# A graph layer with its stream of atom rows cut into half-size groups, light quads spread out, and three rounds behind the last quad

## The chip, the cores and the metric

One core of one Trainium2 chip runs the whole kernel. The metric is the device time of one execution in microseconds (us). Engines are called PE (matrix), DVE (vector), ACT (scalar), POOL (GpSimd) and SP (the queue that issues plain DMAs).

## The reference, cut to what matters

```
h   = relu(layernorm(x))                       # x: 100000 atoms x 256, f32
W   = (softplus(attr @ Wf1 + bf1) - log2) @ Wf2 + bf2     # 25000 edges, attr 64 wide
msg = (h[dst] @ W_in2f) * W * edge_weight
m   = segment_sum(msg, src, 100000)
out = x + h + (softplus(m @ Wo1 + bo1) - log2) @ Wo2 + bo2
```

Only some 22,000 atoms have an edge. For all others `m` is zero, and the last line adds one constant row (`lone_row`) to `x + h`.

## The kernel before, in words

**Setup.** Up to about 115 us the kernel gives every atom that has an edge a dense slot (`slot_table`), zeros the slots' sums in DRAM, and gathers the first rows of `x[dst]`.

**Main loop.** Two jobs run interleaved in 50 rounds. The *quads*: 49 blocks of 512 edges (`QUADS`). The *stream*: 98 groups (`GROUPS`) of 1024 atom rows (`GA = 8` rows a partition), in which out = x + h + constant row is made. A group is two spans of 512 rows. In a span each partition holds 4 rows that lie side by side in DRAM, 4096 bytes.

The stream's unit of work is a *bank*: 2 rows a partition, 256 atoms, one of the two PSUM banks of `ps_u`. For each bank DVE computes statistics (`stream_stats`, `bn_stats` at L802), ACT normalises twice 256 columns into PSUM (`norm_stream`, L475), PE adds the constant row (`add_lone`, L636), and DVE adds `x` and writes `hs` (`combine`, L978). DVE works on the statistics of round r+1 while it combines round r. A normal round has 8 banks (two groups). Before, two rounds are *light* (`LIGHT`, rounds 12 and 36) and have 4.

In round r quad r is begun (its gathered rows normalised, turned and projected, its filter computed) and quad r-1 is finished: DVE marks edges with the same source (`find_equal`, L947), multiplies (`message`), PE merges equal rows, ACT copies the result to `row_now` (`keep_rows`, L494), DVE writes the target slots (`find_rows`, L963). Engines execute their parts in the order written out in the loop over r.

**POOL** has one chain for all quads. For each it issues, in two halves, two accumulating indirect DMAs into `segment_sums` (`add_rows`, L405), and then up to two gathers of `x[dst]` for later quads (L385) and two look-ups of slots (L395). A pair of adds waits until the pair before it has landed. Gathers end after `GATHER_QUADS` = 44 quads, look-ups after 44. ACT's `keep_rows(q)` and DVE's `find_rows(q)` wait until the adds of quad q-4 have landed (`RN` = 4).

**SP** stores a finished group (`out_rows<-hs`) and then loads the group 4 further on into the same buffer (`xs<-in_x`, `XS = 4`). At group `GROUPS - HS`, which is the first of the last round, it first waits for all adds (`added`), loads the sums of four quads, and only then stores that group and the last.

**Final phase.** For each of 49 quads of sums: PE turns them (`f_turn`, L738), ACT copies, PE multiplies (`f_hide`, L747), ACT and DVE make softplus, PE multiplies (`f_mul`, L760), DVE subtracts a constant row (L1078), and POOL adds the rows to the output with four indirect DMAs (L434). These wait for all stream stores.

Of the kernel before, what the change touches and what calls it, by code (L numbers as in the profile page):

```python
# [13 lines left out]
PAD_EDGES = QUADS * QE  # L14
GA = 8
SPANS = 2
GR = GA * P
GROUPS = -(-ATOMS // GR)
OVERLAP = GROUPS * GR - ATOMS
LATE = 2  # L20
ROUNDS = QUADS + LATE // 2
LIGHT = tuple(QUADS * (2 * i + 1) // (2 * LATE) for i in range(LATE))

# [10 lines left out]
OUT_ROWS = OUT_TRASH + 2 * QE  # L34
XS, HS, XG, RN, EN = 4, 2, 21, 4, 2
GATHER_QUADS = QUADS - 5
AHEAD, LN = 5, 8
# [5 lines left out]
BAND = 32  # L43
assert GROUPS == 2 * QUADS and LOW * HIGH > ATOMS and SUM_ROWS == P * ZERO_STEPS * ZERO_A and HC <= P


def build(nc, x, src_cols, dst_cols, attr_t, weight_cols, w_in, wf1, bf1, wf2, bf2, wo1, bo1, wo2, bo2, out):
# [3 lines left out]
    with ctx:  # L51
# [111 lines left out]

        NS = 2 * GA + JT
        stats = sb("stats", [P, 2, NS, 6])
        st_a = sb("st_a", [P, NS])
        st_b = sb("st_b", [P, NS])
        st_c = sb("st_c", [P, NS])
        st_sum = sb("st_sum", [P, NS])
        st_var = sb("st_var", [P, NS])  # L170
# [96 lines left out]

        def groups_in(r):
            return 1 if r in LIGHT else 2

        def first_group(r):
            return 2 * r - sum(1 for q in LIGHT if q < r)

        def has_bank(r, n):
            return n < 4 * groups_in(r)

        assert first_group(ROUNDS) == GROUPS

        @block.sync
        def _(sp):  # L280
# [18 lines left out]
            load(7, wo2_s[:, :, :], by_chunk(wo2))  # L299
            load_x(0)  # L300
            load_x(1)
            load(8, bf1_c[:, :], bf1)
# [6 lines left out]
            load(6, wo1_s[:, :, :], by_chunk(wo1))  # L309
            load_x(2)  # L310
            load_x(3)
            sp.wait_ge(zero_made, 1)
# [17 lines left out]

            for r in range(ROUNDS):
                for g in range(first_group(r), first_group(r + 1)):
                    if g == GROUPS - HS:
                        sp.wait_ge(added, 16 * TILES)
                        for q in range(4):
                            load_sums(q)
                    sp.wait_ge(part_summed, 4 * (g + 1))
                    if g == 1:
                        sp.wait_ge(out_stored[0], 16)
                    sp.dma_start(group_rows(out, g), by_span(hs[:, g % HS])).then_inc(out_stored[g % HS], 16)  # L340
                    if g + XS < GROUPS:
                        load_x(g + XS)
                    if g == first_group(r) and r + 2 < QUADS:
                        sp.wait_ge(filt1_done, r + 1)
                        load_attr(r + 2)
# [94 lines left out]
        def _(act):  # L440
# [13 lines left out]
            def norm_edges(q):  # L454
                if q:
                    act.wait_ge(transposed, q)
                for j in range(JT):
                    c = 2 * GA + j
                    ins = act.activation(h_rows[:, j], xg[:, q % XG, j], ACT.Relu,  # L459
                                         bias=shift[:, q % 2, c:c + 1], scale=rstd[:, q % 2, c:c + 1])  # L460
                ins.then_inc(edges_normed, 1)

            def norm_stream(q, n):
                g, k = first_group(q) + n // 4, n % KC
                part = 4 * g + n % 4
                if n == 0:
                    act.wait_ge(norm_ready, q + 1)
                if part < KC:
                    act.wait_ge(lone_opened, 1)
                else:  # L470
                    act.wait_ge(part_summed, part - KC + 1)
                for i in range(2):
                    a = 2 * (n % 4) + i
                    c = (n // 4) * GA + a
                    ins = act.activation(ps_u[:, k, bass.ts(i, F)], xs[:, g % XS, a], ACT.Relu,  # L475
                                         bias=shift[:, q % 2, c:c + 1], scale=rstd[:, q % 2, c:c + 1])
                ins.then_inc(stream_normed, 1)
# [41 lines left out]
            for r in range(ROUNDS):  # L519
# [8 lines left out]
                if r < QUADS:  # L528
                    first_exp(r)
                if has_bank(r, 4):  # L530
                    norm_stream(r, 4)
                if r < QUADS:
                    copy_edges(r)
                if has_bank(r, 5):
                    norm_stream(r, 5)
                if r < QUADS:
# [45 lines left out]
        def _(pe):  # L582
# [51 lines left out]
            def add_lone(q, n):  # L634
                pe.wait_ge(stream_normed, 4 * first_group(q) + n + 1)
                pe.matmul(ps_u[:, n % KC], all_ones[:, :], flat(lone_parts[:, :, :]), start=False, stop=True,  # L636
                          skip_group_check=True).then_inc(lone_added, 1)
# [63 lines left out]
            for r in range(ROUNDS + 1):  # L701
# [21 lines left out]
                if 1 <= r <= QUADS:  # L723
                    merge(r - 1, 0)
                if r < ROUNDS and has_bank(r, 4):
                    add_lone(r, 4)
                if 1 <= r <= QUADS:
                    merge(r - 1, 1)
                if r < ROUNDS and has_bank(r, 5):
                    add_lone(r, 5)  # L730
# [20 lines left out]
            def f_mul(q):  # L751
                pe.wait_ge(f_soft, q + 1)
                if q:
                    pe.wait_ge(f_rows, q)
                else:
                    pe.wait_ge(part_summed, 4 * GROUPS)
                rows = ps_u[:, :, :].rearrange("p k (a f) -> p (k a) f", f=F)
# [19 lines left out]
        def _(dve):  # L777
# [19 lines left out]

            def stream_stats(q, h, half):
                g = first_group(q) + h
                dve.wait_ge(x_loaded[g % XS], 16 * (g // XS + 1))  # L800
                for a in range(half * 4, half * 4 + 4):
                    ins = dve.bn_stats(stats[:, q % 2, h * GA + a], xs[:, g % XS, a])  # L802
                if h == 1 and half == 1:
                    ins.then_inc(stats_made, 1)

            def edge_stats(q):
                dve.wait_ge(gathered[q % XG], 64 * (q // XG + 1))
                for j in range(JT):
                    ins = dve.bn_stats(stats[:, q % 2, 2 * GA + j], xg[:, q % XG, j])  # L809
                if groups_in(q) == 1:  # L810
                    ins.then_inc(stats_made, 1)

# [3 lines left out]
            def variance_terms(q):  # L816
                dve.wait_ge(stats_made, q + 1)
                me, mo = stats[:, q % 2, :, 1], stats[:, q % 2, :, 4]
                dve.tensor_tensor(st_a[:, :], me, mo, ALU.subtract).then_inc(small_step, 1)
                dve.tensor_tensor(st_sum[:, :], me, mo, ALU.add)  # L820
                dve.tensor_tensor(st_b[:, :], stats[:, q % 2, :, 2], stats[:, q % 2, :, 5], ALU.add
                                  ).then_inc(small_step, 1)
# [6 lines left out]
            def variance(q):  # L829
                small_done(q, 3)  # L830
                dve.scalar_tensor_tensor(out=st_var[:, :], in0=st_b[:, :], scalar=1.0 / F, in1=st_c[:, :],
                                         op0=ALU.mult, op1=ALU.add).then_inc(var_ready, 1)
# [16 lines left out]
            def norm_4(q):  # L849
                small_done(q, 6)  # L850
                dve.scalar_tensor_tensor(out=shift[:, q % 2], in0=st_sum[:, :], scalar=-0.5, in1=rstd[:, q % 2],
                                         op0=ALU.mult, op1=ALU.mult).then_inc(norm_ready, 1)
# [26 lines left out]
            edge_stats(0)  # L879
            for h in range(2):  # L880
                for half in range(2):
                    stream_stats(0, h, half)
            variance_terms(0)
# [89 lines left out]
            def combine(q, n):  # L973
                g, a = first_group(q) + n // 4, 2 * (n % 4)
                if n % 4 == 0 and g >= HS:
                    dve.wait_ge(out_stored[g % HS], 16 * (g // HS))
                dve.wait_ge(lone_added, 4 * g + n % 4 + 1)
                dve.tensor_tensor(flat(hs[:, g % HS, a:a + 2]), ps_u[:, n % KC], flat(xs[:, g % XS, a:a + 2]), ALU.add  # L978
                                  ).then_inc(part_summed, 1)
# [13 lines left out]
            for r in range(ROUNDS):  # L993
                more, wide = r + 1 < ROUNDS, r + 1 < ROUNDS and groups_in(r + 1) == 2
                if 1 <= r <= QUADS:
                    find_equal(r - 1)
                if more:
                    stream_stats(r + 1, 0, 0)
                    stream_stats(r + 1, 0, 1)
                combine(r, 0)  # L1000
# [7 lines left out]
                if r < QUADS:  # L1008
                    cap_exp(r)
                if wide:  # L1010
                    stream_stats(r + 1, 1, 0)
                if has_bank(r, 4):
                    combine(r, 4)
                if wide:
                    stream_stats(r + 1, 1, 1)
                if more:
                    variance_terms(r + 1)
                    variance_square(r + 1)
                if has_bank(r, 5):
                    combine(r, 5)  # L1020
                if more:
# [111 lines left out]
```

## Time and profile before

| | |
|---|---|
| median of 3 runs | 1414.61 us (1407.45 to 1415.62) |
| the profiled execution | 1415.11 us, its span 1413.3 us |
| DVE busy | 1128.2 us, 80% of the span |
| POOL busy | 1048.0 us, 74% |
| ACT busy | 942.7 us, 67% |
| PE busy | 1218.8 us, 86% |
| DMA | 348.04 MB, mean 246 GB/s |

Times in the rows are microseconds from the span's start. The profiled execution stands 0.5 us above the median. The shares are means over three stages with different limits, so the stages have to be read one by one.

### The profile page before, as it was taken

The page shows a single profiled execution, that of the slowest core. Times are in us where ns is not written, and L with a number is a line of the kernel's source. Part 1 is how long each engine was busy: PE and PEld are TensorE (multiplying, and loading weights), DVE is VectorE, ACT ScalarE, POOL GpSimd, SP SyncE. Part 2 cuts the span into 40 slices and gives each one's busy share as a digit, 9 for nine tenths or more (in the row PEclk, how much of TensorE's full clock was granted, in tenths as well). Part 3 has the DMA queues.
Part 4 walks back from the last instruction along what each step waited for, and adds up shares of the span by engine and source line. Part 5 has one row for each costly group of instructions (what it writes and reads, how often), then busy time and mean ns, then how long its engine had stood idle before and what let it go on. Part 6 is the DMA issues. An engine that isn't in the chain of part 4 may idle for free.

```text
span 1413.3 us, 19159 instructions
## 1 busy us (share of the span) xinstructions
PE 1218.8 (86%) x5619; PEld 831.8 (59%) x5619; DVE 1128.2 (80%) x3437; ACT 942.7 (67%) x1867; POOL 1048.0 (74%) x804
## 2 busy tenths in 40 slices
PE   7878888889888888888888888884599999999993
PEld 2224566666666666666666666663376767666672
DVE  8998999999999999999999999993145545454542
ACT  0005899998999999999998999994243434344340
POOL 8877777777677777777777677754188888888886
PEclk9988999999999999999999999997799999999997
DMA  9999899998999999999998999994578787777765
GB/s 307 363 367 350 267 302 303 307 307 251 301 301 301 304 309 305 300 302 311 302 298 253 304 298 301 301 294 80 165 126 144 130 144 131 144 140 134 143 102 56
DMA packets 168873, 348.04 MB, mean 246 GB/s; under 512 B 20960, under 2 KB 105920, under 8 KB 168768
## 3 DMA queue, kind: packets, MB, share of 16 engines
q1 hardware_dynamic: 96640, 268.78, 55.8%
q0 software_dynamic: 72128, 78.02, 33.3%
q8 instruction: 45, 0.74, 0.2%
q14 instruction: 60, 0.49, 0.1%
HBM read 163.21 MB, written 183.53 MB: 245 GB/s over the span
## 4 chain that ended last, share of the span: by engine, by line
DVE 44%; POOL 23%; issue 15%; DMA 13%; PE 2%; ACT 1%; SPq 0%; DVEq 0%; POOLq 0%; ACTq 0%
POOL out_rows L434 19%; DVE stats L802 11%; DVE hs L978 10%; DMA segment_sums<-row_now,add_idx 9%; DVE stats L809 3%; DVE high_hot L858 3%; DVE edge_a L988 3%; DVE equal L947 3%; DMA xs<-in_x 3%; DVE msg L970 3%; DVE low_hot L857 3%; POOL segment_sums L405 2%; DVE edge_a L983 1%; POOL look_now L395 1%; POOL xg L385 1%
## 5 line engine op out<-in xcount | busy, mean ns | idle before, releaser
L475 ACT ACTIVATE ps_u<-xs,shift,rstd 128x256 f32<-128x256 f32 x784 | 406.4, 564 | 76.8 <-PE ps_u L631 47.6
L405 POOL DMA_INDIRECT segment_sums<-row_now,add_idx x196 | 314.8, 1606 | 143.4 <-DMA segment_sums<-row_now,add_idx 83.1
L434 POOL DMA_INDIRECT out_rows<-xg,out_idx x196 | 317.2, 1618 | 91.0 <-issue 62.7
L802 DVE BATCH_NORM_STATS2 stats<-xs 128x6 f32<-128x256 f32 x784 | 268.7, 409 | 3.7 <-DMA xs<-in_x 3.7
L978 DVE TENSOR_TENSOR hs<-ps_u,xs 128x512 f32<-128x512 f32 x392 | 258.3, 679 | 12.8 <-PE ps_u L636 12.7
L385 POOL DMA_INDIRECT xg<-in_x,dst_i x196 | 216.1, 1103 | 59.6 <-issue 58.0
L395 POOL DMA_INDIRECT look_now<-slot_table,look_idx x196 | 194.1, 990 | 62.1 <-issue 55.5
L636 PE MATMUL ps_u<-lone_parts,all_ones 128*128 128x512 bf16 x392 | 143.4, 386 | 69.0 <-ACT ps_u L475 66.1
L1061 DVE TENSOR_SCALAR edge_a<-edge_a 128x1024 f32<-128x1024 f32 x49 | 35.6, 727 | 195.9 <-ACT edge_a L560 195.9
L664 PE MATMUL ps_f<-wf_s,edge_a 128*128 128x256 f32 x784 | 182.3, 386 | 0.0
L760 PE MATMUL ps_u<-wo_s,edge_b 128*128 128x256 f32 x784 | 179.1, 382 | 2.4 <-DVE xg L1078 2.4
L644 PE MATMUL ps_h<-w_in_s,edge_a 128*128 128x256 f32 x784 | 178.5, 381 | 0.0
L644 PEld LDWEIGHTS ps_h<-w_in_s,edge_a 128*128 128x128 f32 x784 | 150.6, 192 | 19.4
L664 PEld LDWEIGHTS ps_f<-wf_s,edge_a 128*128 128x128 f32 x784 | 145.0, 190 | 28.7 <-issue 11.1
L760 PEld LDWEIGHTS ps_u<-wo_s,edge_b 128*128 128x128 f32 x784 | 146.4, 192 | 21.4 <-issue 3.2
L636 PEld LDWEIGHTS ps_u<-lone_parts,all_ones 128*128 128x128 bf16 x392 | 38.1, 97 | 137.5 <-ACT ps_u L475 129.1
L560 ACT ACTIVATE edge_a<-ps_a,bo_c 128x512 f32<-128x512 f32 x50 | 31.6, 683 | 115.1 <-PE ps_a L747 115.1
L560 ACT ACTIVATE edge_a<-ps_h,bo_c 128x512 f32<-128x512 f32 x48 | 30.3, 683 | 107.7 <-PE ps_h L747 107.7
L459 ACT ACTIVATE edge_b<-xg,shift,rstd 128x256 f32<-128x256 f32 x196 | 101.9, 605 | 0.0
L594 PE MATMUL ps_a<-high_hot,low_hot 128*128 128x392 f16 x392 | 85.2, 344 | 15.0 <-DVE high_hot L858 14.9
L747 PE MATMUL ps_a<-msg,wo_s 128*128 128x512 f32 x200 | 92.1, 604 | 1.2 <-ACT msg L552 1.2
L747 PE MATMUL ps_h<-msg,wo_s 128*128 128x512 f32 x192 | 86.4, 593 | 1.5 <-ACT msg L552 1.5
(131 smaller groups left out, 1919.9 us busy)
## 6 DMA issues: line engine op xcount, KB each, us to landing
xs<-in_x SPq DMA_DIRECT2D x98, 1024.0 KB, 8.3
out_rows<-hs SPq DMA_DIRECT2D x98, 1024.0 KB, 5.3
segment_sums<-zeros SPq DMA_DIRECT2D x5, 5280.0 KB, 48.3
row_now<-segment_sums SPq DMA_DIRECT2D x49, 528.0 KB, 3.8
attr<-in_attr_t SPq DMA_DIRECT2D x49, 128.0 KB
xg<-in_x,dst_i POOLq DMA_INDIRECT x196, 5.7
look_now<-slot_table,look_idx POOLq DMA_INDIRECT x196
segment_sums<-row_now,add_idx POOLq DMA_INDIRECT x196
```

The lines of the kernel that those rows point to most:

```text
L385: pool.indirect_dma_start(xg[:, q % XG, j], None, x[:, :], at(dst_i[:, t:t + 1])).then_inc(gathered[q % XG], 16)
L395: pool.indirect_dma_start(look_now[:, q % LN, j:j + 1], None, table[:, :], at(look_idx[:, t:t + 1])).then_inc(looked[q % LN], 16)
L405: pool.indirect_dma_start(sums[:, :], at(add_idx[:, q % RN, j:j + 1]), row_now[:, q % RN, j], None, compute_op=ALU.add).then_inc(added, 16)
L434: pool.indirect_dma_start(out[:, :], at(out_idx[:, q % 4, j:j + 1]), f_out_rows[:, q % 4, j], None, compute_op=ALU.add).then_inc(out_added ...
L475: ins = act.activation(ps_u[:, k, bass.ts(i, F)], xs[:, g % XS, a], ACT.Relu, bias=shift[:, q % 2, c:c + 1], scale=rstd[:, q % 2, c:c + 1])
L636: pe.matmul(ps_u[:, n % KC], all_ones[:, :], flat(lone_parts[:, :, :]), start=False, stop=True, skip_group_check=True).then_inc(lone_added, 1)
L644: ins = pe.matmul(rows[:, j], h_t[:, k, bass.ts(j, P)], w_in_s[:, k], start=(k == 0), stop=(k == KC - 1))
L664: ins = pe.matmul(ps_f[:, w, bass.ts(j % 2, F)], soft[:, k, bass.ts(j, P)], wf2_s[:, k], start=False, stop=(j % 2 == 1 and k == KC - 1))
L747: ins = pe.matmul((ps_a, ps_h)[q % 2][:, c], wo1_s[:, k, bass.ts(c, P)], f_sums_t[:, q % 2, k], start=(k == 0), stop=(k == KC - 1))
L760: ins = pe.matmul(rows[:, j], f_soft_rows[:, q % 2, k, bass.ts(j, P)], wo2_s[:, k], start=(k == 0), stop=(k == KC - 1))
L802: ins = dve.bn_stats(stats[:, q % 2, h * GA + a], xs[:, g % XS, a])
L978: dve.tensor_tensor(flat(hs[:, g % HS, a:a + 2]), ps_u[:, n % KC], flat(xs[:, g % XS, a:a + 2]), ALU.add).then_inc(part_summed, 1)
```

## The change

A group becomes 512 rows (`GA = 4`, `GROUPS` = 196, two banks a group); the tiles `xs` and `hs` keep their size with twice the buffers (8 and 4). Its spans are of 256 rows, and a partition's piece in a span is 2048 bytes. All 392 banks are numbered in one row, and a round takes 8 of them, or 6 in a light round. There are twelve light rounds (3, 7, 11, 15, 19, 23, 27, 31, 35, 39, 43 and 47) and 52 rounds, so rounds 49, 50 and 51 lie behind the last quad; quad 48 is finished in round 49, and rounds 50 and 51 have the stream alone. Gathers are spread over 42 quads instead of 44. Two small DVE additions in each round become one over twice the width (`st_two`).

```diff
-GA = 8
+GA = 4
 SPANS = 2
 GR = GA * P
...
-LATE = 2
-ROUNDS = QUADS + LATE // 2
-LIGHT = tuple(QUADS * (2 * i + 1) // (2 * LATE) for i in range(LATE))
+GB = GA // 2
+BANKS = GROUPS * GB
+FULL = 8
+LATE = 24
+ROUNDS = QUADS + LATE // FULL
+LIGHTS = LATE // GB
+LIGHT = tuple(2 + (QUADS - 2) * (2 * i + 1) // (2 * LIGHTS) for i in range(LIGHTS))
...
-XS, HS, XG, RN, EN = 4, 2, 21, 4, 2
-GATHER_QUADS = QUADS - 5
+XS, HS, XG, RN, EN = 8, 4, 21, 4, 2
+GATHER_QUADS = QUADS - 7
...
-        def groups_in(r):
-            return 1 if r in LIGHT else 2
-
-        def first_group(r):
-            return 2 * r - sum(1 for q in LIGHT if q < r)
+        def banks_in(r):
+            return FULL - GB if r in LIGHT else FULL
+
+        def first_bank(r):
+            return FULL * r - GB * sum(1 for q in LIGHT if q < r)
...
             for r in range(ROUNDS):
-                for g in range(first_group(r), first_group(r + 1)):
+                ended = range(first_bank(r) // GB, first_bank(r + 1) // GB)
+                for g in ended:
                     if g == GROUPS - HS:
                         sp.wait_ge(added, 16 * TILES)
                         for q in range(4):
                             load_sums(q)
-                    sp.wait_ge(part_summed, 4 * (g + 1))
+                    sp.wait_ge(part_summed, GB * (g + 1))
...
-                    if g == first_group(r) and r + 2 < QUADS:
+                    if g == ended[0] and r + 2 < QUADS:
                         sp.wait_ge(filt1_done, r + 1)
                         load_attr(r + 2)
...
-                dve.tensor_tensor(st_sum[:, :], me, mo, ALU.add)
-                dve.tensor_tensor(st_b[:, :], stats[:, q % 2, :, 2], stats[:, q % 2, :, 5], ALU.add
+                dve.tensor_tensor(st_two[:, :, :], stats[:, q % 2, :, 1:3], stats[:, q % 2, :, 4:6], ALU.add
                                   ).then_inc(small_step, 1)
...
             for r in range(ROUNDS):
...
                 if more:
-                    stream_stats(r + 1, 0, 0)
-                    stream_stats(r + 1, 0, 1)
+                    for n in range(4):
+                        stream_stats(r + 1, n)
...
-                if wide:
-                    stream_stats(r + 1, 1, 0)
-                if has_bank(r, 4):
-                    combine(r, 4)
-                if wide:
-                    stream_stats(r + 1, 1, 1)
                 if more:
+                    stream_stats(r + 1, 4)
+                    stream_stats(r + 1, 5)
+                combine(r, 4)
+                if more:
+                    for n in (6, 7):
+                        if has_bank(r + 1, n):
+                            stream_stats(r + 1, n)
```

## Rows read from the trace of the kernel before

**Rows 1.** Busy time by stretch: us, PE, PEld, DVE, ACT, POOL, clock, DMA, GB/s

```profile
310.40:327.20 16.80, 15.06 (x77) 11.10 (x76) 14.48 (x45) 16.36 (x35) 12.74 (x11) 1.00 1.01 306
327.20:342.40 15.20, 13.39 (x70) 10.23 (x68) 14.96 (x50) 11.68 (x25) 12.15 (x10) 1.00 0.99 305
...
497.20:514.50 17.30, 15.15 (x76) 10.84 (x75) 17.16 (x54) 15.97 (x34) 12.41 (x11) 1.00 1.00 306
...
959.80:974.20 14.40, 9.81 (x36) 6.54 (x34) 8.04 (x21) 9.85 (x20) 6.68 (x5) 0.88 0.52 111
974.20:1003.00 28.80, 0.05 (x1) 0.08 (x2) 0.00 (x0) 0.00 (x0) 11.95 (x8) 0.53 0.46 73
1003.00:1024.60 21.60, 18.97 (x62) 11.30 (x63) 6.57 (x17) 7.45 (x12) 0.02 (x1) 0.83 0.58 201
...
1024.60:1413.30 388.70, 366.94 (x1507) 255.27 (x1505) 183.92 (x424) 149.26 (x233) 317.16 (x196) 0.97 0.74 127
```

**Rows 2.** Chain that ended last, in order of time: start, us, what

```profile
994.97 3.90 DMA segment_sums<-row_now,add_idx
...
998.88 3.93 DMA row_now<-segment_sums
...
1002.95 1.96 PE ps_f L738 x8
...
1024.58 1.55 POOL out_rows L434
```

**Rows 3.** POOL in order of time: start, us, what, idle before and its releaser

```profile
159.61 1.63 POOL L405 DMA_INDIRECT segment_sums<-row_now,add_idx  x1 [0.30 <-issue]
...
508.18 1.62 POOL L405 DMA_INDIRECT segment_sums<-row_now,add_idx  x1 [1.96 <-DMA segment_sums<-row_now,add_idx]
...
517.11 1.62 POOL L405 DMA_INDIRECT segment_sums<-row_now,add_idx  x1 [0.30 <-issue]
...
993.11 1.55 POOL L405 DMA_INDIRECT segment_sums<-row_now,add_idx  x1 [3.12 <-DMA segment_sums<-row_now,add_idx]
```

**Rows 4.** DVE in order of time, ends of rounds and neighbouring instructions

```profile
136.87 0.17 DVE L851 SCALAR_TENSOR_TENSOR shift<-st_sum,rstd 128x20 f32<-128x20 f32 x1
...
935.68 1.40 DVE L802 BATCH_NORM_STATS2 stats<-xs 128x6 f32<-128x256 f32 x4
936.99 0.67 DVE L978 TENSOR_TENSOR hs<-ps_u,xs 128x512 f32<-128x512 f32 x1
...
939.22 0.19 DVE L821 TENSOR_TENSOR st_b<-stats 128x20 f32<-128x20 f32 x1
...
959.03 0.68 DVE L978 TENSOR_TENSOR hs<-ps_u,xs 128x512 f32<-128x512 f32 x1
959.63 0.17 DVE L851 SCALAR_TENSOR_TENSOR shift<-st_sum,rstd 128x20 f32<-128x20 f32 x1
...
973.45 0.69 DVE L978 TENSOR_TENSOR hs<-ps_u,xs 128x512 f32<-128x512 f32 x1 [0.57 <-PE ps_u L636]
```

**Rows 5.** Page, costliest groups: count, busy us, mean ns, idle before

```profile
L475 ACT ACTIVATE ps_u<-xs,shift,rstd 128x256 f32<-128x256 f32 x784 | 406.4, 564 | 76.8 <-PE ps_u L631 47.6
...
L636 PE MATMUL ps_u<-lone_parts,all_ones 128*128 128x512 bf16 x392 | 143.4, 386 | 69.0 <-ACT ps_u L475 66.1
```

**Rows 6.** Page, DMA issues: KB each, us to landing

```profile
xs<-in_x SPq DMA_DIRECT2D x98, 1024.0 KB, 8.3
out_rows<-hs SPq DMA_DIRECT2D x98, 1024.0 KB, 5.3
```

**Rows 7.** Plain DMA queue from 500 to 700 us: packets, MB, share of 16 engines

```profile
q1 hardware_dynamic: 14312, 50.50, 72.5%
```

**Rows 8.** The same queue from 60 to 100 us

```profile
q1 hardware_dynamic: 10393, 10.94, 80.8%
```

**Rows 9.** GB/s in 40 slices from 497.2 to 514.4 us

```profile
GB/s 196 210 320 360 419 419 448 438 333 295 238 353 419 391 391 410 345 220 208 170 65 17 75 420 438 391 362 276 191 210 238 333 419 362 400 400 322 332 227 192
```

**Rows 10.** SP's queue, one store of a group

```profile
497.15 0.38 SPq L340 DMA_DIRECT2D out_rows<-hs  x1
```

More of the change, by code:

```diff
@@ L19 @@
 OVERLAP = GROUPS * GR - ATOMS
-LATE = 2
-ROUNDS = QUADS + LATE // 2
-LIGHT = tuple(QUADS * (2 * i + 1) // (2 * LATE) for i in range(LATE))
+GB = GA // 2
[5 more added lines that the diff above has]
+LIGHT = tuple(2 + (QUADS - 2) * (2 * i + 1) // (2 * LIGHTS) for i in range(LIGHTS))
+assert len(set(LIGHT)) == LIGHTS and FULL * ROUNDS == BANKS + LATE
 LOW, HIGH = 256, 392
@@ L43 @@
 BAND = 32
-assert GROUPS == 2 * QUADS and LOW * HIGH > ATOMS and SUM_ROWS == P * ZERO_STEPS * ZERO_A and HC <= P
+assert GROUPS == 4 * QUADS and LOW * HIGH > ATOMS and SUM_ROWS == P * ZERO_STEPS * ZERO_A and HC <= P
 def build(nc, x, src_cols, dst_cols, attr_t, weight_cols, w_in, wf1, bf1, wf2, bf2, wo1, bo1, wo2, bo2, out):
@@ L162, in build @@
         out_idx = sb("out_idx", [P, 4, JT], i32)
-        NS = 2 * GA + JT
+        NS = 2 * FULL + JT
         stats = sb("stats", [P, 2, NS, 6])
         st_a = sb("st_a", [P, NS])
-        st_b = sb("st_b", [P, NS])
         st_c = sb("st_c", [P, NS])
-        st_sum = sb("st_sum", [P, NS])
+        st_two = sb("st_two", [P, NS, 2])
         st_var = sb("st_var", [P, NS])
@@ L266, in by_span @@
             return tile.rearrange("p (s a) f -> p s (a f)", s=SPANS)
-        def groups_in(r):
-            return 1 if r in LIGHT else 2
-        def first_group(r):
-            return 2 * r - sum(1 for q in LIGHT if q < r)
+        def banks_in(r):
+            return FULL - GB if r in LIGHT else FULL
+        def first_bank(r):
+            return FULL * r - GB * sum(1 for q in LIGHT if q < r)
         def has_bank(r, n):
-            return n < 4 * groups_in(r)
-        assert first_group(ROUNDS) == GROUPS
+            return n < banks_in(r)
         @block.sync
@@ L299, in _ @@
             load(7, wo2_s[:, :, :], by_chunk(wo2))
-            load_x(0)
-            load_x(1)
+            for g in range(XS // 2):
+                load_x(g)
             load(8, bf1_c[:, :], bf1)
@@ L309, in _ @@
             load(6, wo1_s[:, :, :], by_chunk(wo1))
-            load_x(2)
-            load_x(3)
+            for g in range(XS // 2, XS):
+                load_x(g)
             sp.wait_ge(zero_made, 1)
@@ L457, in norm_edges @@
                 for j in range(JT):
-                    c = 2 * GA + j
+                    c = 2 * FULL + j
                     ins = act.activation(h_rows[:, j], xg[:, q % XG, j], ACT.Relu,
@@ L463, in norm_stream @@
             def norm_stream(q, n):
-                g, k = first_group(q) + n // 4, n % KC
-                part = 4 * g + n % 4
+                bank = first_bank(q) + n
+                g, k = bank // GB, bank % KC
                 if n == 0:
                     act.wait_ge(norm_ready, q + 1)
-                if part < KC:
+                if bank < KC:
                     act.wait_ge(lone_opened, 1)
                 else:
-                    act.wait_ge(part_summed, part - KC + 1)
+                    act.wait_ge(part_summed, bank - KC + 1)
                 for i in range(2):
-                    a = 2 * (n % 4) + i
-                    c = (n // 4) * GA + a
+                    a, c = 2 * (bank % GB) + i, 2 * n + i
                     ins = act.activation(ps_u[:, k, bass.ts(i, F)], xs[:, g % XS, a], ACT.Relu,
@@ L529, in _ @@
                     first_exp(r)
-                if has_bank(r, 4):
-                    norm_stream(r, 4)
+                norm_stream(r, 4)
                 if r < QUADS:
                     copy_edges(r)
-                if has_bank(r, 5):
-                    norm_stream(r, 5)
+                norm_stream(r, 5)
                 if r < QUADS:
@@ L634, in add_lone @@
             def add_lone(q, n):
-                pe.wait_ge(stream_normed, 4 * first_group(q) + n + 1)
-                pe.matmul(ps_u[:, n % KC], all_ones[:, :], flat(lone_parts[:, :, :]), start=False, stop=True,
+                bank = first_bank(q) + n
+                pe.wait_ge(stream_normed, bank + 1)
+                pe.matmul(ps_u[:, bank % KC], all_ones[:, :], flat(lone_parts[:, :, :]), start=False, stop=True,
                           skip_group_check=True).then_inc(lone_added, 1)
@@ L724, in _ @@
                     merge(r - 1, 0)
-                if r < ROUNDS and has_bank(r, 4):
+                if r < ROUNDS:
                     add_lone(r, 4)
@@ L728, in _ @@
                     merge(r - 1, 1)
-                if r < ROUNDS and has_bank(r, 5):
+                if r < ROUNDS:
                     add_lone(r, 5)
@@ L755, in f_mul @@
                 else:
-                    pe.wait_ge(part_summed, 4 * GROUPS)
+                    pe.wait_ge(part_summed, BANKS)
                 rows = ps_u[:, :, :].rearrange("p k (a f) -> p (k a) f", f=F)
@@ L796, in _, with stream_stats @@
             dve.wait_ge(key_step, 2)
[L798 to L803, printed above, removed]
+            def stream_stats(q, n):
+                bank = first_bank(q) + n
+                g, a = bank // GB, 2 * (bank % GB)
+                if bank % GB == 0:
+                    dve.wait_ge(x_loaded[g % XS], 16 * (g // XS + 1))
+                for i in range(2):
+                    ins = dve.bn_stats(stats[:, q % 2, 2 * n + i], xs[:, g % XS, a + i])
+                if n == banks_in(q) - 1:
                     ins.then_inc(stats_made, 1)
@@ L808, in edge_stats @@
                 for j in range(JT):
-                    ins = dve.bn_stats(stats[:, q % 2, 2 * GA + j], xg[:, q % XG, j])
-                if groups_in(q) == 1:
-                    ins.then_inc(stats_made, 1)
+                    dve.bn_stats(stats[:, q % 2, 2 * FULL + j], xg[:, q % XG, j])
             def small_done(q, n):
@@ L830, in variance @@
                 small_done(q, 3)
-                dve.scalar_tensor_tensor(out=st_var[:, :], in0=st_b[:, :], scalar=1.0 / F, in1=st_c[:, :],
+                dve.scalar_tensor_tensor(out=st_var[:, :], in0=st_two[:, :, 1], scalar=1.0 / F, in1=st_c[:, :],
                                          op0=ALU.mult, op1=ALU.add).then_inc(var_ready, 1)
@@ L850, in norm_4 @@
                 small_done(q, 6)
-                dve.scalar_tensor_tensor(out=shift[:, q % 2], in0=st_sum[:, :], scalar=-0.5, in1=rstd[:, q % 2],
+                dve.scalar_tensor_tensor(out=shift[:, q % 2], in0=st_two[:, :, 0], scalar=-0.5, in1=rstd[:, q % 2],
                                          op0=ALU.mult, op1=ALU.mult).then_inc(norm_ready, 1)
@@ L879, in _ @@
             edge_stats(0)
-            for h in range(2):
-                for half in range(2):
-                    stream_stats(0, h, half)
+            for n in range(banks_in(0)):
+                stream_stats(0, n)
             variance_terms(0)
@@ L973, in combine @@
             def combine(q, n):
-                g, a = first_group(q) + n // 4, 2 * (n % 4)
-                if n % 4 == 0 and g >= HS:
+                bank = first_bank(q) + n
+                g, a = bank // GB, 2 * (bank % GB)
+                if bank % GB == 0 and g >= HS:
                     dve.wait_ge(out_stored[g % HS], 16 * (g // HS))
-                dve.wait_ge(lone_added, 4 * g + n % 4 + 1)
-                dve.tensor_tensor(flat(hs[:, g % HS, a:a + 2]), ps_u[:, n % KC], flat(xs[:, g % XS, a:a + 2]), ALU.add
+                dve.wait_ge(lone_added, bank + 1)
+                dve.tensor_tensor(flat(hs[:, g % HS, a:a + 2]), ps_u[:, bank % KC], flat(xs[:, g % XS, a:a + 2]), ALU.add
                                   ).then_inc(part_summed, 1)
@@ L993, in _ @@
             for r in range(ROUNDS):
-                more, wide = r + 1 < ROUNDS, r + 1 < ROUNDS and groups_in(r + 1) == 2
+                more = r + 1 < ROUNDS
                 if 1 <= r <= QUADS:
@@ L1009, in _ @@
                     cap_exp(r)
-                if wide:
-                    stream_stats(r + 1, 1, 0)
-                if has_bank(r, 4):
-                    combine(r, 4)
-                if wide:
-                    stream_stats(r + 1, 1, 1)
-                if more:
+                if more:
+                    stream_stats(r + 1, 4)
[5 more added lines that the diff above has]
+                            stream_stats(r + 1, n)
                     variance_terms(r + 1)
                     variance_square(r + 1)
-                if has_bank(r, 5):
-                    combine(r, 5)
+                combine(r, 5)
                 if more:
```

## The prediction

> **What bounds the kernel now.** I read the busy time by stretch first, then the chain of waits backwards from the first add to the output, and then POOL and DVE in order of time.
>
> Three stages show. In a normal round of the main loop DVE is busy 17.16 of 17.30 us, ACT 15.97, PE 15.15 [rows 1], and a round takes 17.1 us when undisturbed. From the end of round 0 to the end of round 48 pass 959.80 - 137.04 = 822.8 us [rows 4]. The last stream bank is combined at 974.14 [rows 4].
>
> Then comes a hole. From 974.2 to 1003.0 PE, DVE and ACT do nothing, and POOL issues 8 adds [rows 1]. The chain says why: the last pair of adds lands at 998.87, the sums land 3.93 us after 998.88, PE turns them at 1002.95, and the first scatter to the output starts at 1024.58, 21.6 us later [rows 2]. The stretch from there to the end, 388.7 us, has PE busy 367 us and 196 scatters [rows 1]; nothing of the change touches it.
>
> So the time is: when the final phase may begin, plus 21.6, plus 388.7, plus 1.8 us around the span. The beginning is the later of two events, the end of the stream (974.1) and the landing of all adds plus the load of sums (998.9 + 4.1). Now the adds are 28.8 us late. POOL's chain runs from 159.61 to 998.87 [rows 2, 3], 839 us for 49 quads, nearly without a wait for new rows: it is a chain in its own right.
>
> **Light rounds.** The work of 392 banks stays. A light round has 2 banks less. DVE's combine starts the next instruction after 0.60 us (959.03 to 959.63), four `bn_stats` take 1.31 us (935.68 to 936.99) [rows 4]. So a light round is 1.2 us shorter in combines, and the round ahead of it 1.3 us in statistics. But the second gain will not all be had: the round ahead of the light one in the trace (310.4 to 327.2) had 14.48 us of DVE work and took 16.80, with ACT busy 16.36; the light one itself had 14.96 and took 15.20 [rows 1]. ACT sets a floor near 16.8 for a round with 8 banks and a quad. The merged addition saves at most the 0.19 us of one instruction [rows 4], and as such neighbours overlap and the new one is twice as wide I take 0.1 a round.
>
> Rounds 1 to 48 then are 24 x 17.0 + 12 x 16.7 (ahead of a light one) + 12 x 15.8 (17.1 - 1.2 - 0.1) = 798 us. The same count for before, 44 x 17.1 + 2 x 16.8 + 2 x 15.2 = 816.4, is 6.4 short of 822.8: disturbances, among them late `xs` loads. Halved groups should take half of these away (below), so 801. Round 48 ends at 137 + 801 = 938, 21.8 us earlier.
>
> **Three rounds behind.** Before, round 49 takes 14.4 us, only 8.04 of them DVE work [rows 1]. Now it has also 16 `bn_stats` (5.2 us) and the small terms (0.8), in part in the idle time: 15.5. In rounds 50 and 51 no quad covers the loop of the two PSUM banks: ACT 2 x 0.5 (0.564 each, overlapping), PE 0.39 and its start, DVE 0.6, some 2.2 us for two banks [rows 4, 5]. Laid out in order, round 50 takes 2.6 (four banks' statistics), 2 combines, two loop turns, 1.3 + 1.3 of further statistics, the wait for the seed, 2 combines: 13.8. Round 51 has no statistics: 1.5 to fill, then 8 banks at 1.0 to 1.1: 9.5. Together 38.8, so the stream ends near 977 (before 974.1). The bounds are busy time alone (13.6 + 10.8 + 5 = 29.4, end 968) and full rounds (51, end 989).
>
> **POOL's chain.** Per pair of adds, start to start, I averaged the 97 intervals of POOL's timeline, of which two stand in [rows 3]. With two gathers and two look-ups behind it a pair takes 9.33 us (44 cases, least 8.93); with one gather 8.25 (24, 7.68); with two look-ups alone 8.05 (20, 7.09); with nothing 7.13 (9, 6.41). What lies above the least is waiting for the landing of the adds, as at 508.18 (1.96 us) but not at 517.11 [rows 3]. Gathers over 42 quads give 42, 28, 18 and 9 pairs of these kinds. At the old means that is 832 us and 5.8 to land the last: adds end at 997.5. At the least values 784, ending at 943. The price turns on how fast adds land. They share the 16 DMA engines with the stream, whose store and load come now as bursts of 2 MB; the rate in a round swings between 17 and 448 GB/s [rows 9]. With packets of half the time and bursts of half the size an add should seldom meet the long tail, so I take 9.0, 7.85, 7.7 and 7.5 us: 806, ending at 966. To this I add 9 us, about one half-round, for slips of phase: around each light round the trace shows POOL fall back by some 8 us against DVE (the start of a quad's first add less the end of its `find_rows`, from the two timelines, goes from 5 to 12.5 us over quads 10 to 13 and from 14 to 22 over 34 to 37). So the adds are in at 975. They can't be earlier than about 967: quad 48's rows are kept some 14 us into round 49 (952), and two pairs and a landing need 15. A lag of over three quads would stop ACT and DVE (`RN`), but POOL's lag stays below 40 us even at the old means.
>
> **DMA.** The stream's bytes stay; packets are 2048 instead of 4096 bytes. At 500 to 700 us a packet of the plain queue took 0.725 x 16 x 200 / 14312 = 0.162 us for 3528 bytes on average, 46 ns a KB [rows 7]; at 60 to 100 us, nearly all 1056-byte packets of zeros, 0.808 x 16 x 40 / 10393 = 0.050 us for 1053 bytes, 47 ns a KB [rows 8]. A quarter of the size cost 3% a byte, so half of it costs nothing to 3%; of 12.4 us a round that is at most 0.4. In a round only some 3 of 40 slices, 1.3 us, are nearly empty [rows 9], so this fits. Now a load lands 8.3 us after its issue [rows 6], and a half-round is 8.55: hardly any margin. Loads of half the size are issued as soon as two banks are done and land earlier, which is where I see the 3 us above. SP issues four stores, four loads and the attribute load in a round, some 5 us by its 0.38 us for a store [rows 10] and a little more for a load, and is idle otherwise. Its new early wait for `filt1_done` holds back only the next store, two banks away: nothing.
>
> The Trainium skill speaks against this edit: "DMA: Bandwidth & Descriptors", section "Bandwidth", asks for DMAs of 1 MiB and more and gives a fixed 2.0 us to each. By that a 512 KB transfer would be an estimated 3.2 us, two of them 6.4 against 4.4. The trace does not agree that this adds up in a queue: the load issued 0.4 us behind a store lands at 8.3 + 0.4, only 3.4 us after the store's 5.3 [rows 6].
>
> **The sum.** Adds at 975, sums at 979, later than the stream's 977. 1003.0 - 979 = 24 us earlier, with the same 21.6 us of start-up (PE starts it from a low clock, 0.53 granted in the hole [rows 1]; rounds 50 and 51 leave it nearly idle too) and the same final phase. 1415.1 - 24 = 1391 us; from the median it would be 1390.5.
>
> **The rivals.** *(a) The adds stay the bound at their old pace.* POOL's means hold, adds end at 997.5, and only 1.4 us are won: 1413.7. For it speaks that POOL's chain needs no row from the loop that is late; against it that its excess over the least is waiting for DMA, and that this is just what smaller bursts alter. *(b) Light rounds shorten nothing.* If all rounds stay at 17 us, round 48 ends at 137 + 816 = 953, the stream at 992, and with sums ready the gain is 11: 1404. Against it the light round of 15.20 us [rows 1]. In between lies all that is partly so. *(c) Slower: the DMA engines become the bound.* In place: every round of the main loop, where the stream's data wait on packets. If a byte costs a fifth more, the plain queue's 12.4 us a round [rows 7] grow by 2.5; the empty slices take 1.3 [rows 9], and 1.2 x 48 = 58 us are added: 1415 - 24 + 58 = 1449. It decides from 14% a byte upward (0.5 us a round eats the 24). Against it the 3% for a quarter of the size [rows 7, 8].
>
> **How the numbers follow.** The forecast has 0.6, (a) 0.2, (b) 0.1, (c) 0.1. The forecast's own range: from stream and adds at their floors (968 to 971, gain 32, 1383) to the stream's full rounds (989, gain 14, 1401). The range of 8 in 10 takes (b) in and most of (a): 1383 to 1414. One per cent, 14 us, is about what a measurement of this kernel can tell from no change. Faster by over 1% (below 1400.5): nearly all of the forecast and some of the values between it and (a) and (b), 0.67; within 1%: 0.23; slower 0.1.
>
> **What would show it.** The main loop: light rounds near 15.8 us, those ahead of them near 16.7. The hole after the last `combine` shrinks from 28.8 us to under 5. POOL's pairs: bare waits of L405 for its own DMA fall. Rounds 50 and 51 together near 23 us. The final phase still 388 us. Wrong if pairs keep their means, if `bn_stats` waits for `xs` in many rounds, or if the first scatter comes later than 22 us after the stream's end.

## The result and the profile after

The changed kernel takes 1428.01 us (median of 6, 1422.13 to 1437.39) against 1411.23 us: a ratio of 1.0133, 95% interval 1.0111 to 1.0156. It is slower, by 1.3%. The forecast was 1391 us and faster. In some of the experiments below a few runs lie more than 1.5% above the fastest of the same kernel, and kernels are compared by their other runs.

The profiled execution took 1427.37 us, its span 1425.6. Its stretches, with the columns of [rows 1] (us, PE, PEld, DVE, ACT, POOL, clock, DMA, GB/s):

```profile
291.60:308.50 16.90, 15.16 (x77) 11.20 (x76) 15.70 (x48) 16.46 (x35) 13.51 (x11) 1.00 1.02 314
308.50:324.60 16.10, 14.06 (x72) 10.15 (x70) 15.89 (x50) 13.58 (x29) 13.04 (x11) 1.00 1.04 314
341.90:359.10 17.20, 14.94 (x76) 10.88 (x75) 17.05 (x52) 16.00 (x34) 13.22 (x12) 1.00 1.01 309
947.80:963.70 15.90, 9.88 (x35) 6.51 (x33) 14.00 (x45) 10.02 (x22) 6.23 (x4) 0.84 1.03 293
963.70:977.70 14.00, 4.86 (x8) 0.84 (x8) 11.28 (x33) 8.65 (x18) 6.21 (x4) 0.50 0.91 253
977.70:988.90 11.20, 4.86 (x8) 0.83 (x8) 5.60 (x9) 8.15 (x16) 6.17 (x4) 0.50 0.48 94
988.90:1014.50 25.60, 0.01 (x1) 0.04 (x1) 0.00 (x0) 0.00 (x0) 9.36 (x7) 0.50 0.46 72
1014.50:1036.90 22.40, 19.77 (x62) 11.62 (x63) 6.56 (x17) 7.45 (x12) 0.00 (x0) 0.80 0.58 199
1036.90:1425.60 388.70, 366.98 (x1507) 255.19 (x1505) 184.47 (x424) 149.49 (x233) 315.84 (x196) 0.97 0.74 127
```

The first two are the round ahead of a light one and the light one (round 11): 16.90 and 16.10 us. Then a normal round, then rounds 49, 50 and 51. After them the hole is still there: 25.6 us in which PE, DVE and ACT do nothing and POOL issues its last adds, against 28.8 before [rows 1]. The final phase is the same 388.7 us. The light rounds and the tail are as built; the wait that they were to cover now comes later, behind the later end of the stream.

The chain that ended last, at the same places as [rows 2] (start, us, what):

```profile
1006.76 3.93 DMA segment_sums<-row_now,add_idx
...
1010.70 3.65 DMA row_now<-segment_sums
...
1014.49 1.96 PE ps_f L739 x8
...
1017.61 6.58 PE ps_a L748 x8
...
1036.92 1.55 POOL out_rows L437
```

The last add lands at 1010.69 instead of 998.87, 11.8 us later, and the first scatter follows 12.3 us later than before. That is the whole difference of the spans (1425.6 - 1413.3 = 12.3). POOL's first pair, one in a bad stretch, and the last (start, us, idle before):

```profile
160.17 1.63 POOL L408 DMA_INDIRECT segment_sums<-row_now,add_idx  x1 [0.30 <-issue]
...
812.96 1.62 POOL L408 DMA_INDIRECT segment_sums<-row_now,add_idx  x1 [4.03 <-DMA segment_sums<-row_now,add_idx]
...
1004.90 1.55 POOL L408 DMA_INDIRECT segment_sums<-row_now,add_idx  x1 [2.96 <-DMA segment_sums<-row_now,add_idx]
```

The chain starts where it did [rows 3] and needs 850.5 us instead of 839. At 812.96 it waited 4.03 us for its own landing though POOL issued two look-ups between the pairs. The page has this in one line (busy us, mean ns, idle before and what ended it) and, for the stream, in two (KB, us to landing):

```profile
L408 POOL DMA_INDIRECT segment_sums<-row_now,add_idx x196 | 319.0, 1627 | 158.5 <-DMA segment_sums<-row_now,add_idx 111.3
...
xs<-in_x SPq DMA_DIRECT2D x196, 512.0 KB, 5.9
out_rows<-hs SPq DMA_DIRECT2D x196, 512.0 KB, 4.5
```

Before, the same line's waits for its own DMA came to 83.1 us. So the pairs wait longer for the landing of the adds before them, and for next to nothing else. The plain queue between 500 and 700 us, beside [rows 7]:

```profile
q1 hardware_dynamic: 25926, 48.22, 70.6%
```

That is 0.0871 us for a packet of 1860 bytes on average, 47 ns a KB against 46: a byte costs 2% more, within the nothing to 3% that was said.

DVE at the ends of rounds 0 and 48 and at the last combine, beside [rows 4]:

```profile
136.48 0.17 DVE L851 SCALAR_TENSOR_TENSOR shift<-st_two,rstd 128x20 f32<-128x20 f32 x1
...
947.63 0.17 DVE L851 SCALAR_TENSOR_TENSOR shift<-st_two,rstd 128x20 f32<-128x20 f32 x1
...
988.20 0.69 DVE L978 TENSOR_TENSOR hs<-ps_u,xs 128x512 f32<-128x512 f32 x1 [0.22 <-PE ps_u L637]
```

Rounds 1 to 48 take 811 us (before 822.8), the stream ends at 988.9 (before 974.1).

### The profile page after: what moved, and what is told of

It reads as the page before. It is cut to its first block and busy times, and to the rows that moved or that the text cites. A ratio compares the mean times of both kernels' runs of the same rounds, so it can differ in the third digit from the quotient of the medians.

```text
span 1425.6 us, 19424 instructions
## 1 busy us (share of the span) xinstructions
PE 1225.3 (86%) x5619; PEld 834.0 (59%) x5619; DVE 1131.8 (79%) x3403; ACT 944.5 (66%) x1871; POOL 1043.4 (73%) x804
## 5 line engine op out<-in xcount | busy, mean ns | idle before, releaser
L408 POOL DMA_INDIRECT segment_sums<-row_now,add_idx x196 | 319.0, 1627 | 158.5 <-DMA segment_sums<-row_now,add_idx 111.3
L398 POOL DMA_INDIRECT look_now<-slot_table,look_idx x196 | 189.3, 966 | 62.0 <-issue 56.1
L637 PE MATMUL ps_u<-lone_parts,all_ones 128*128 128x512 bf16 x392 | 147.3, 397 | 88.4 <-ACT ps_u L477 85.4
L645 PEld LDWEIGHTS ps_h<-w_in_s,edge_a 128*128 128x128 f32 x784 | 150.4, 192 | 19.5
L665 PEld LDWEIGHTS ps_f<-wf_s,edge_a 128*128 128x128 f32 x784 | 144.9, 190 | 28.8 <-issue 11.1
L748 PE MATMUL ps_a<-msg,wo_s 128*128 128x512 f32 x200 | 92.9, 608 | 1.2 <-ACT msg L552 1.2
L748 PE MATMUL ps_h<-msg,wo_s 128*128 128x512 f32 x192 | 86.4, 593 | 1.5 <-ACT msg L552 1.5
```

The lines of the kernel that those rows point to most:

```text
L398: pool.indirect_dma_start(look_now[:, q % LN, j:j + 1], None, table[:, :], at(look_idx[:, t:t + 1])).then_inc(looked[q % LN], 16)
L408: pool.indirect_dma_start(sums[:, :], at(add_idx[:, q % RN, j:j + 1]), row_now[:, q % RN, j], None, compute_op=ALU.add).then_inc(added, 16)
L637: pe.matmul(ps_u[:, bank % KC], all_ones[:, :], flat(lone_parts[:, :, :]), start=False, stop=True, skip_group_check=True).then_inc(lone_ad ...
L645: ins = pe.matmul(rows[:, j], h_t[:, k, bass.ts(j, P)], w_in_s[:, k], start=(k == 0), stop=(k == KC - 1))
L665: ins = pe.matmul(ps_f[:, w, bass.ts(j % 2, F)], soft[:, k, bass.ts(j, P)], wf2_s[:, k], start=False, stop=(j % 2 == 1 and k == KC - 1))
L748: ins = pe.matmul((ps_a, ps_h)[q % 2][:, c], wo1_s[:, k, bass.ts(c, P)], f_sums_t[:, q % 2, k], start=(k == 0), stop=(k == KC - 1))
```

## The experiments

Each kernel was timed beside the kernel before on the same chip, and its ratio is to that; "waits" is what L405 or L408 waited for its own DMA in the profiled execution (before 83, changed 111).

**Which part does it.** Four kernels with one or two parts undone.

```diff
# e1_wide_packets, on the changed kernel
-SPANS = 2
+SPANS = 1
# e2_few_light, on the changed kernel
-LATE = 24
+LATE = 8
# e3_before_2k, on the kernel before
-SPANS = 2
+SPANS = 4
# e4_both: e1 and e2 together
```

> The changed kernel with SPANS = 1: groups of 512 rows and twelve light rounds as changed, but packets of 4096 bytes again. If the 2048-byte packets make the adds land later, POOL's pairs return at least to their old means (9.3, 8.25, 8.05, 7.1 us), the adds end at 998 us or earlier and the time is 1412 us or less. If the halved transfers or the faster quads do it, the adds end again near 1010 us and the time is 1427 us.

> The changed kernel with LATE = 8: four light rounds and one round behind the last quad, packets of 2048 bytes and groups of 512 rows kept. If the light rounds push POOL out of step with the stream's transfers, the adds end near 999 us as before and the time is 1413 us. If packets or transfers of half the size do it, the adds end near 1010 us and the time stays at 1425 to 1430 us.

> The kernel before with SPANS = 4: groups of 1024 rows in 1 MB transfers, but in packets of 2048 bytes. If the packets are the cause, the adds land later, they end near 1010 us and the time is 1425 us. If not, it stays within 3 us of before.

> The changed kernel with SPANS = 1 and LATE = 8: of the change only the transfers of half the size stay, with the old packets and one round behind. If the half-size transfers alone do harm, the time is 1425 us; if packets or light rounds do, it is 1405 to 1412 us.

| kernel | transfer, packet, light rounds | median us | ratio, interval | waits |
|---|---|---|---|---|
| e1 | 512 KB, 4096 B, 12 | 1443.6 | 1.0179 (1.0083 to 1.0275) | 128 |
| changed | 512 KB, 2048 B, 12 | 1428.0 | 1.0133 (1.0111 to 1.0156) | 111 |
| e4 | 512 KB, 4096 B, 4 | 1416.1, 1438.3, 1439.3, 1449.9 | none | 92 |
| e2 | 512 KB, 2048 B, 4 | 1416.2 | 1.0036 (0.9998 to 1.0073) | 91 |
| e3 | 1024 KB, 2048 B, 2 | 1423.4 | 1.0065 (1.0029 to 1.0100) | 86 |

(For e4 its four runs.) Twelve light rounds instead of four, and with them three rounds behind the last quad instead of one, cost 12 us in the medians (e2 to the changed kernel), and the intervals of the two ratios lie apart. Pieces of 2048 bytes cost the old 1 MB transfers some 9 us (e3). Whether 4096 bytes do harm in transfers of half the size is not shown: the interval of e1 takes in that of the changed kernel, and of e4's four runs the shortest, which is the profiled one, stands with e2 in time (1416.1 against e2's profiled 1414.8) and in waits, while the others lie 22 us and more above it. None of the causes written down beforehand fits all four kernels. The line of e1 in the profile:

```profile
L408 POOL DMA_INDIRECT segment_sums<-row_now,add_idx x196 | 318.2, 1624 | 178.1 <-DMA segment_sums<-row_now,add_idx 127.8 <-issue 49.4 <-ACT row_now L496 0.9
```

**Is POOL's chain the bound?** Take its in-loop gathers away in both kernels.

```diff
# e5 on the changed kernel, e6 on the kernel before
-                    for t in gathers[2 * w:2 * w + 2]:
-                        gather(t)
...
-                dve.wait_ge(gathered[q % XG], 64 * (q // XG + 1))
+                dve.wait_ge(gathered[q % XG], 64)
```

> The changed kernel without the 112 gathers that POOL issues in the loop (quads 21 to 48 use the rows of the first 21, so the edges' results differ). If POOL's chain of adds alone keeps the change from paying, it now keeps up: every pair takes some 8.05 us, the adds end at 979 us, the stream at 989 us sets the start, and the time is 1402 us. If the time stays near 1427 us, something else holds the changed kernel.

> The kernel before without the same 112 gathers. The adds of quad 48 then start when its rows are kept (973 us) and end near 988 us: 1404 us, about the same as the changed kernel without gathers, so that three rounds behind the last quad would be worth 2 us at most even with POOL out of the way. By my prediction's terms the changed kernel should be some 10 us ahead.

e5 took 1400.7 us (1400.3 to 1401.1; ratio 0.9949, 0.9933 to 0.9966), e6 1400.2 us (0.9934, 0.9905 to 0.9963). So POOL's chain is what holds both kernels, the changed one by 27 us, and with gathers out of it the two are level. (Their own traffic, 14.7 of 348 MB, goes with them.) My "10 us ahead" is refuted too. The chain of waits of e5:

```profile
978.67 1.07 ACT ps_u L475 x2
979.84 3.79 DMA segment_sums<-row_now,add_idx
983.64 3.60 DMA row_now<-segment_sums
987.38 1.96 PE ps_f L737 x8
```

The adds land at 983.6 and the stream ends at 987.2; in e6 the adds land at 987.0 and the stream ends at 974.5. So three rounds behind the last quad do cover the tail of the adds, as meant, but they push the stream's own end out by as much as they save.

**What does the chain wait for?** Take one direction of the stream's traffic away from the changed kernel.

```diff
# e9_after_no_loads
-                    if g + XS < GROUPS:
-                        load_x(g + XS)
...
# e10_after_no_stores
-                    sp.dma_start(group_rows(out, g), by_span(hs[:, g % HS])).then_inc(out_stored[g % HS], 16)
```

(with the waits for these transfers; the page gives 111 us for what the next text calls 99)

> The changed kernel without the stream's loads behind the first eight groups (later groups use the same rows of x, so the stream's output differs); stores stay. If POOL's adds are late because they share the DMA engines with the stream, its waits (99 us in the changed kernel) fall to under 40, the adds end when quad 48 allows (near 980 us) and the end of the stream (988 us) sets the time: 1400 us. If they are late for a reason inside POOL, the time stays at 1427 us.

> The changed kernel without the stream's stores (its output is not written), loads kept. The same two cases: 1400 us if contention with the stores makes the adds late, 1427 us if not. If one of the two directions does all the harm, only that kernel reaches 1400 us.

e9 took 1398.2 us (ratio 0.9918, 0.9893 to 0.9943), e10 1396.0 us (0.9905, 0.9872 to 0.9938). The line of e9, then of e10:

```profile
L406 POOL DMA_INDIRECT segment_sums<-row_now,add_idx x196 | 315.2, 1608 | 117.1 <-issue 52.1 <-DMA segment_sums<-row_now,add_idx 36.9 <-ACT row_now L494 19.5
```

```profile
L405 POOL DMA_INDIRECT segment_sums<-row_now,add_idx x196 | 318.6, 1625 | 122.8 <-DMA segment_sums<-row_now,add_idx 67.4 <-issue 54.8 <-ACT row_now L491 0.6
```

Of 111 us 37 are left without loads and 67 without stores; in e9 POOL begins to wait for rows instead (ACT 19.5 us), so it has caught up. From 300 to 500 us the DMA engines' busy share falls from 1.00 in the changed kernel to 0.71 in e9 and 0.75 in e10. The last pair of adds starts at 966.5 us in e9 and 968.2 in e10, and the stream, which ends at 985.0 and 983.9, sets the time. So the adds are late because of the stream's traffic, and it takes both halves of it: with either one gone they are in time. Whether the adds lose that time in the DMA engines or in DRAM no run here tells.

**Light rounds spread or together.**

```diff
# e7_light_late
-LIGHT = tuple(2 + (QUADS - 2) * (2 * i + 1) // (2 * LIGHTS) for i in range(LIGHTS))
+LIGHT = tuple(QUADS - 1 - LIGHTS + i for i in range(LIGHTS))
```

> The changed kernel with its twelve light rounds all together at the end (rounds 36 to 47). If each single light round knocks the adds out of a good phase against the stream's transfers, this has one such knock instead of twelve, POOL's waits fall back to 85 us and the time is 1415 us. If only the mean pace counts (POOL can't follow quads at 16.8 us), or the adds meet more traffic throughout, it stays at 1425 to 1430 us.

1421.3 us (1.0080, 1.0029 to 1.0132), waits 98: between the two. POOL's pace by stretches of quads, from the starts of their first adds (us a quad), tells more:

| kernel | quads 6 to 18 | 18 to 30 | 30 to 42 |
|---|---|---|---|
| before | 17.6 | 17.2 | 17.7 |
| changed | 17.0 | 18.15 | 18.1 |
| e2, four light rounds | 18.3 | 17.0 | 17.0 |
| e7, light rounds 36 to 47 | 17.2 | 17.2 | 18.1 |

In e7 POOL is slow where the light rounds are. But the changed kernel, with three light rounds beside each stretch and as many gathers in each, goes through the first at 17.0, and e2 is slow in the first, with one light round beside it. So a light round is not slow for POOL by itself. Nor do the DMA engines move more where POOL is slow. The three stretches of the changed kernel, then the last two of e7, with the columns of [rows 1]:

```profile
266.30:470.10 203.80, 179.75 (x889) 131.04 (x888) 198.69 (x599) 187.47 (x388) 157.57 (x128) 1.00 1.00 295
470.10:688.00 217.90, 191.82 (x952) 139.93 (x951) 212.51 (x643) 200.32 (x415) 156.59 (x129) 1.00 0.99 291
688.00:905.60 217.60, 192.45 (x953) 140.03 (x951) 212.48 (x644) 200.86 (x417) 157.25 (x129) 1.00 0.99 294
```

```profile
475.20:681.30 206.10, 179.78 (x889) 130.54 (x890) 204.39 (x614) 191.99 (x397) 158.09 (x129) 1.00 1.03 305
681.30:898.90 217.60, 195.12 (x968) 144.68 (x968) 204.83 (x624) 195.26 (x402) 157.57 (x129) 1.00 0.92 273
```

The slow stretch of e7 moves 273 GB/s, its fast one 305.

**Taking time out of the chain.**

```diff
# e8_few_light_ahead3: e2 with
-AHEAD, LN = 5, 8
+AHEAD, LN = 3, 8
# e11 on the kernel before, e12 on the changed one ("even")
+                half = (len(gathers) + 1) // 2
                 for w in range(2):
                     add_rows(q, w)
-                    for t in gathers[2 * w:2 * w + 2]:
+                    for t in (gathers[:half], gathers[half:])[w]:
# e15: e11 and AHEAD = 4;  e16: e2 and "even"
```

> The changed kernel with four light rounds (LATE = 8, 1416 us) and look-ups 3 quads ahead instead of 5: eight look-ups move from ahead of the first add (10 us of POOL, of which 5 stood beyond the first rows) to the last quads, whose adds wait 4 us for their own landing anyway. If POOL's chain is the bound, 5 us are won: 1411 us. If it is not, nothing changes.

> The kernel before with a quad's gathers spread evenly over its two halves: with two gathers one behind each pair of adds instead of both behind the first. 20 quads then have two pairs at 8.25 us instead of 9.33 and 8.05, 18 us less in POOL's chain; the adds can't end before some 988 us, so 1404 to 1407 us if that chain is the bound. If waiting for a landing only moves to another pair, 1411 us as before.

> The changed kernel with the same even spread of gathers. 14 quads with two pairs at 8.52 us instead of 9.28 and 8.39: 9 us less, 1418 us, if POOL's chain is the bound; 1427 us if not.

> The kernel before with gathers spread evenly and look-ups 4 quads ahead instead of 5: four look-ups move from ahead of the first add to quad 44, whose adds wait for their landing anyway. If POOL's chain is the bound this wins up to 5 us over the even spread alone (1407 us): 1403 us. If a start some us earlier is lost again in waits, 1407 us.

> The changed kernel with four light rounds and gathers spread evenly. The even spread took 4 us off the kernel before and 10 us off the changed one; here 1416 us less 4 to 9 is 1407 to 1412 us if POOL's chain is the bound.

| kernel | median us (range) | ratio, interval | waits |
|---|---|---|---|
| e8 | 1417.3 (1404.8 to 1447.4) | 1.0046 (1.0017 to 1.0075) | 87 |
| e11 | 1407.1 (1400.9 to 1416.4) | 0.9981 (0.9951 to 1.0012) | 68 |
| e12 | 1400.5, 1408.9, 1426.1, 1428.5 | none | 83 |
| e15 | 1408.5 (1403.6 to 1417.6) | 0.9988 (0.9961 to 1.0015) | 81 |
| e16 | 1413.7 (1403.1 to 1427.0) | 1.0002 (0.9960 to 1.0044) | 76 |

(For e12 its four runs; two lie near 1405 us and two near 1427, so they allow no verdict.) Even gathers go the right way in e11 and e16 (4 us in the medians against before, 2 against e2), but neither is clear of before, and e15's earlier start adds nothing to e11. e8 is the telling miss: its chain starts at 156.0 us instead of e2's 159.9, and its last add starts at 995.3 against 995.6. What is won in POOL's instructions comes back as slower pairs.

**The packet's size by itself.**

```diff
# e13_few_light_1k: e2 with SPANS = 4
# e14_before_8k, on the kernel before
-SPANS = 2
+SPANS = 1
```

> The changed kernel with four light rounds (LATE = 8) and spans of 128 rows: transfers of 512 KB in packets of 1024 bytes. At 4096 bytes this kernel took 1439 us, at 2048 bytes 1416. If smaller packets let the adds pass sooner, it is 1410 us or less; if what counts is how many packets each of the 16 engines gets for a transfer (8 at 4096 bytes, 16 at 2048, 32 here; 16 and 32 gave 1411 and 1423 us with 1 MB transfers), it is 1420 to 1425 us.

> The kernel before with one span a group: 1 MB transfers in pieces of 8192 bytes, 8 for each engine. If few large packets keep the adds waiting, the time is 1425 to 1440 us, as with 512 KB and 4096 bytes. If the size of a packet has no part in it, 1411 us.

e13 took 1420.8 us (1.0076, 1.0042 to 1.0110), waits 92; e14 1409.1 us (1.0005, 0.9963 to 1.0048), waits 77. With 1 MB transfers pieces of 8192, 4096 and 2048 bytes give 1.0005, 1, 1.0065; with 512 KB transfers and four light rounds 2048 and 1024 bytes give 1.0036 and 1.0076, with intervals that overlap, and 4096 bytes stay open (e4). Only the 1.0065 of 2048 bytes in 1 MB transfers is clear of the next larger piece.

## Why the prediction was wrong

The step that failed is POOL's chain, in it the argument that smaller bursts let an add land sooner. I put the adds' end at 975 us and it was 1010.7; that is 35.7 of the 36.4 us between 1391 and the profiled 1427.4. The rest is a start-up of 22.4 instead of 21.6 (PE's granted clock had been 0.50, its lower level of 1.2 GHz, for 50 us; the granted clock in the start-up was 0.80 against 0.83, and the first quad's eight matrix products of L748 took 6.58 us against 5.78 before), less 0.2 in the load of sums.

- *POOL's pairs.* I took 9.0, 7.85, 7.7 and 7.5 us for the four kinds. Averaged over the changed timeline they are 9.28 (42), 8.52 (28), 8.39 (18) and 7.28 (9); 42 x 9.28 + 28 x 8.52 + 18 x 8.39 + 9 x 7.28 + 5.8 = 851, with the start at 160.2 the measured 1011. The middle two rose by 0.3 us over before where I had them fall by 0.4. That smaller bursts make an add land sooner was no measurement: the stream's bytes stayed, and the waits for landings rose from 83 to 111 us. The old means, which I had, would have given 997.5 and 1413.7. The sum had a slip besides: my own four prices give 803.9 us, and with 5.8 for the last landing and the 9 us for slips the adds would end at 978, not 975. (The least values likewise give 775 and 5.8, not 784.)
- *The rival.* (a), the adds as the bound, is what happened, and it went 14 us beyond its price. What its price left out is that twelve light rounds make the chain slower: 12 us between e2 and the changed kernel, which differ in their light rounds and in what follows from their number. Around the two old light rounds I had seen POOL lose 8 us each time and charged 9 us for all twelve.
- *Light rounds.* 16.10 and 16.90 us against 15.8 and 16.7, which leaves 17.3 on average for the others, not 17.0. That makes 811 us for rounds 1 to 48, not 801. The tail took 15.9 + 14.0 + 11.2 = 41.1, not 38.8. So the stream ended at 989, not 977, and even without POOL's chain (e5) the gain is that of e6. Two terms were too small, by 10 and 2 us. This result hides them, but they are fatal to the idea: had the adds been at 975, the time would have been about 1402.
- *DMA.* Rival (c) did not occur: 2% a byte, `bn_stats` waited for `xs` 2.9 us in all. The start-up, the final phase and the sum loads were as said. The Trainium skill's advice against transfers under 1 MiB ("DMA: Bandwidth & Descriptors", section "Bandwidth"), with the fixed 2.0 us that the same page gives in its section "Anatomy of one DMA — SWDGE (gpsimd) path", came to an estimated 6.4 us for two halves. That section speaks of DMAs that GpSimd issues, and the stream's are issued by SP. In this trace a half store lands at 4.5 us and the half load issued 0.4 us behind it at 5.9, so the two overlap. The transfers of e2, half in size and in pieces, cost at most 0.7%.

Not settled: why twelve light rounds make the chain slower. Denser traffic, on the mean of a stretch, is ruled out by the rates above. That POOL falls into a worse phase against the stream's transfers, and stays in it, fits the stretches at 17.0 and at 18.1 us a quad, but no run shows what moves it from one to the other.

## What to carry to other kernels

Before making more room behind a chain, ask whether the chain is fed late or is slow itself: here it waited for nothing but its own landings, so feeding it earlier could win nothing. If its waits are for DMA, price them at the measured mean, with the change's traffic beside it as a risk upward only. A test that takes work out of the chain (e5, e6) tells in one run what a rearrangement around it can be worth.

## What the runs showed that was not expected

Times of the kernel before scatter in two groups: of 19 runs beside the first experiments nine lie at 1406.7 to 1411.8, nine at 1415.0 to 1417.4, one at 1427.0. On the other chips the second group is smaller or missing: 3 of 20 runs (1417.5 to 1422.6, the rest at 1405.7 to 1411.1), 2 of 14 above 1415 us, and 10 of 31 at 1414.6 to 1418.6, beside 18 at 1406.0 to 1412.4 and three near 1430. In the trace of before POOL's lag behind DVE stays at 5, 12.5 or 22 us for ten rounds and more and then changes by 7 to 9 us, about half a round (8.55 us); in e2 it creeps from 4 to 27 us over quads 0 to 15 and then stays there for thirty quads. A chain of DMAs that never waits for the stream can thus keep step with it for long. An earlier start (e8) can then be lost completely.
